# Seven banks for gate and up in the second FFN, a shorter wait for Q, an earlier addition of x

### What does this kernel compute?

```python
x = _layernorm(x + _L0_attn_ref(x, ...))
x = _layernorm(x + _L0_ffn_ref(x, ...))    # ternary weights, hidden 2048
x = _layernorm(x + _L1_attn_ref(x, ...))
x = _layernorm(x + _L1_ffn_ref(x, ...))    # NF4 weights, hidden 1376

qkv = jnp.einsum('bsc,cf->bsf', x, Wqkv) + bqkv
attn = jax.nn.softmax(jnp.einsum('bqd,bkd->bqk', q, k) * scale, axis=-1)
return jnp.einsum('bqd,dc->bqc', jnp.einsum('bqk,bkd->bqd', attn, v), Wo) + bo

# _L1_ffn_ref, on weights rounded to the NF4 code in blocks of 64
gate = jnp.einsum('bsd,hd->bsh', x, dq1)
up = jnp.einsum('bsd,hd->bsh', x, dq2)
h = jax.nn.silu(gate) * up
return jnp.einsum('bsh,dh->bsd', h, dq3)
```

### What was edited?

In tiles 4 to 19 of the second FFN gate rotates over the four banks of X and up over Y[1], Y[2], Y[3]; waits are set to fit. Before the first down projection TensorE waits until the last three up tiles are read. In the second attention Q's copy by ScalarE moves ahead of the wait for the transposed weights, which now stands between it and the exponentials. VectorE adds the last batch's first-FFN sums to x after the first batch's maxima, ahead of K's and V's copies. The last stripe of w1 and w2 is split at tile 59 in place of 62.

```diff
-W12_AT = (15, 20, 27, 33, 40, 48, 54, 62)
+W12_AT = (15, 20, 27, 33, 40, 48, 54, 59)
...
+DEEP0, DEEP1 = 4, 2 * NT1 - 2
+
+
+def deep(l, n):
+    return l == 1 and DEEP0 <= n < DEEP1
...
-        def gate_ps(n):
-            return X[(2 * n) % 4]
-
-        def up_ps(n):
-            return X[(2 * n + 1) % 4]
+        def gate_ps(l, n):
+            return X[n % 4] if deep(l, n) else X[2 * n % 4]
+
+        def up_ps(l, n):
+            return Y[1 + n % 3] if deep(l, n) else X[(2 * n + 1) % 4]
...
             act.wait_ge(v_bq, 2)
             act.wait_ge(nf.stt, STEPS0)
+            q_evac(1, 0)
+
             act.wait_ge(s_wt, 32 * NSTR)
-            q_evac(1, 0)
             for b in range(B):
                 exps(1, b)
...
+            def wait_up(l, n):
+
+                if lo_on_pool(l, n):
+                    pe.wait_ge(ff[l].h, n + 1)
+                else:
+                    wait_lo(pe, l, n)
+
...
                 if n < 2:
                     pe.wait_ge(a.exp, 4 * (B - 1) + 2 * n + 1)
+                elif deep(l, n) and n in (DEEP0 + 1, DEEP0 + 3):
+
+                    wait_up(l, DEEP0 - 2 if n == DEEP0 + 1 else DEEP0 - 1)
+                elif deep(l, n):
+                    pe.wait_ge(f.silu, n - 3 if n >= DEEP0 + 4 else DEEP0 - 1 if n == DEEP0 else DEEP0)
+                elif l == 1 and n in (DEEP1, DEEP1 + 1):
+
+                    pe.wait_ge(f.silu, DEEP1 - 3 if n == DEEP1 else DEEP1 - 1)
                 else:
+
                     pe.wait_ge(f.silu, n - 1)
...
                 if n < 2:
                     pe.wait_ge(a.exp, 4 * (B - 1) + 2 * n + 2)
-                elif lo_on_pool(l, n - 2):
-                    pe.wait_ge(f.h, n - 1)
+                elif deep(l, n) and n < DEEP0 + 3:
+                    pe.wait_ge(a.y_rd, 4 * (B - 1) + 2 + n % 3)
+                elif l == 1 and n in (DEEP1, DEEP1 + 1):
+
+                    pe.wait_ge(f.silu, DEEP1 - 2 if n == DEEP1 else DEEP1)
                 else:
-                    wait_lo(pe, l, n - 2)
+                    wait_up(l, n - 3 if deep(l, n) else n - 2)
...
                         if t == 0:
                             pe.wait_ge(r_lo, 1)
                             pe.wait_ge(s_wt, 32 * (NSTR + 4))
+                            for n in range(DEEP1 - 3, DEEP1):
+                                wait_up(1, n)
...
             for b in range(B):
                 maxima(1, b)
+                if b == 0:
+                    add_x(B - 1, range(TT))
                 if b:
                     y_evac(1, b - 1)
...
                     v_evac(1, b + 1)
-                    if b == 0:
-                        add_x(B - 1, range(TT))
                     pt_copy(1, b)
```

More of the change, by code:

```diff
@@ L294, in build @@
         XT = (3, 2, 0, 1)
-        def gate_ps(n):
-            return X[(2 * n) % 4]
-        def up_ps(n):
-            return X[(2 * n + 1) % 4]
+        def gate_ps(l, n):
+            return X[n % 4] if deep(l, n) else X[2 * n % 4]
+        def up_ps(l, n):
+            return Y[1 + n % 3] if deep(l, n) else X[(2 * n + 1) % 4]
         def last_ps(h):
-            return (Y[TT - 1], gate_ps(N1 - 1))[h][:, 0:256]
+            return (Y[TT - 1], gate_ps(1, N1 - 1))[h][:, 0:256]
         s_bcol = sem("s_bcol")
@@ L419, in hidden_in @@
         def hidden_in(l, n):
-            return sring[:, n % 2, :] if lo_on_pool(l, n) else up_ps(n)[:, :]
+            return sring[:, n % 2, :] if lo_on_pool(l, n) else up_ps(l, n)[:, :]
         def wait_xt(eng, k):
@@ L795, in silu @@
                     wait(act, f.h, n - 1)
-                act.activation(sring[:, n % 2, :], gate_ps(n)[:, :], ACT.Silu, scale=sc).then_inc(f.silu, 1)
+                act.activation(sring[:, n % 2, :], gate_ps(l, n)[:, :], ACT.Silu, scale=sc).then_inc(f.silu, 1)
             def hi0(n):
@@ L1094, in gate_up @@
                 for i, (w, x) in enumerate(ops[0]):
-                    m = pe.matmul(gate_ps(n)[:, :], w, x, start=(i == 0), stop=(i == len(ops[0]) - 1))
+                    m = pe.matmul(gate_ps(l, n)[:, :], w, x, start=(i == 0), stop=(i == len(ops[0]) - 1))
                 m.then_inc(f.g_mm, 1)
@@ L1098, in gate_up @@
                     pe.wait_ge(a.exp, 4 * (B - 1) + 2 * n + 2)
-                elif lo_on_pool(l, n - 2):
-                    pe.wait_ge(f.h, n - 1)
+                elif deep(l, n) and n < DEEP0 + 3:
+                    pe.wait_ge(a.y_rd, 4 * (B - 1) + 2 + n % 3)
+                elif l == 1 and n in (DEEP1, DEEP1 + 1):
+                    pe.wait_ge(f.silu, DEEP1 - 2 if n == DEEP1 else DEEP1)
                 else:
-                    wait_lo(pe, l, n - 2)
+                    wait_up(l, n - 3 if deep(l, n) else n - 2)
                 for i, (w, x) in enumerate(ops[1]):
-                    m = pe.matmul(up_ps(n)[:, :], w, x, start=(i == 0), stop=(i == len(ops[1]) - 1))
+                    m = pe.matmul(up_ps(l, n)[:, :], w, x, start=(i == 0), stop=(i == len(ops[1]) - 1))
                 m.then_inc(f.u_mm, 1)
@@ L1392, in silu_up @@
                 dve.wait_ge(f.silu, n + 1)
-                STT(out=hidden_in(l, n), in0=up_ps(n)[:, :], scalar=sc, in1=sring[:, n % 2, :], op0=ALU.mult,
+                STT(out=hidden_in(l, n), in0=up_ps(l, n)[:, :], scalar=sc, in1=sring[:, n % 2, :], op0=ALU.mult,
                     op1=ALU.mult).then_inc(f.h, 1)
@@ L1401, in hidden_lo @@
                 hi, lo = (hring[n % 3], lring[n % 3]) if l == 0 else hidden1(n // NT1, n % NT1)
-                TTo(lo, up_ps(n)[:, :], hi, ALU.subtract).then_inc(f.lo_d, 1)
+                TTo(lo, up_ps(l, n)[:, :], hi, ALU.subtract).then_inc(f.lo_d, 1)
             def steps(which):
```

### Where does the old version spend its time?

How to read it: one execution, slowest core, us unless ns; L and a number is a source line. 1 busy time by engine, 2 the same in 40 slices (tenths; PEclk the granted TensorE clock), 3 DMA queues, 4 the chain that set the end, 5 groups by cost and what they waited for, 6 DMA issues and landing times.

```text
span 896.5 us, 11029 instructions
## 1 busy us (share of the span) xinstructions
PE 861.9 (96%) x4017; PEld 413.1 (46%) x4017; DVE 601.5 (67%) x870; ACT 487.9 (54%) x614; POOL 356.6 (40%) x197
## 2 busy tenths in 40 slices
PE   7999999999999998999989999988999999999996
PEld 4556444444444433444545544433444444444444
DVE  1377978898999889898846767879731532233255
ACT  4778776866887677777634434887720322022110
POOL 0554634779668848786570202355500000000000
PEclk9999999999999999999999999998999999999999
DMA  8960711142344221522320000223110111000101
GB/s 347 415 253 1 304 65 45 25 102 54 57 97 74 83 55 66 121 37 64 80 56 1 1 1 1 56 68 68 33 32 1 24 25 48 0 1 1 48 38 57
DMA packets 84149, 65.08 MB, mean 73 GB/s; under 512 B 75392, under 2 KB 76416, under 8 KB 81280
## 3 DMA queue, kind: packets, MB, share of 16 engines
q1 hardware_dynamic: 83520, 63.34, 24.3%
q10 hardware_dynamic: 576, 1.05, 0.4%
HBM read 42.09 MB, written 4.19 MB: 52 GB/s over the span
## 4 chain that ended last, share of the span: by engine, by line
PE 61%; DVE 16%; ACT 7%; DVEq 6%; issue 5%; POOL 4%; DMA 1%; SPq 0%; ACTq 0%; POOLq 0%
PE bank L1104 13%; PE bank L1095 13%; PE bank L1191 12%; DVEq L1414 4%; PE bank L980 4%; DVE big L1413 4%; PE bank L1163 3%; PE bank L1013 3%; PE bank L1055 3%; DVE sring L1393 3%; PE bank L1032 3%; PE bank L992 2%; DVE w_reg L1375 2%; POOL attn L647 1%; ACT attn L762 1%
## 5 line engine op out<-in xcount | busy, mean ns | idle before, releaser
L1104 PE MATMUL bank<-x_reg,big 128*128 128x512 f16 x1040 | 244.7, 382 | 9.6 <-DVE attn L1402 5.9
L1095 PE MATMUL bank<-x_reg,big 128*128 128x512 f16 x1040 | 243.1, 380 | 0.0
L1104 PEld LDWEIGHTS bank<-x_reg,big 128*128 128x128 fp8e4 (+1 forms) x1040 | 101.8, 98 | 135.2 <-DVE attn L1402 7.9
L1095 PEld LDWEIGHTS bank<-x_reg,big 128*128 128x128 fp8e4 (+1 forms) x1040 | 102.0, 98 | 126.1 <-issue 5.8
L647 POOL TENSOR_TENSOR attn<-sring,attn 128x512 f16<-128x512 f32 x64 | 114.2, 1786 | 83.8 <-ACT attn L806 82.8
L1163 PE MATMUL bank<-big,attn 128*128 128x512 fp8e4 x512 | 122.5, 382 | 7.4 <-POOL attn L647 5.6
L796 ACT ACTIVATE sring<-bank,g_sc 128x512 f32<-128x512 f32 x108 | 73.1, 677 | 97.8 <-PE bank L1095 91.0
L1413 DVE TENSOR_TENSOR big<-big,attn 128x1408 f32<-128x1408 f32 x42 | 81.0, 1928 | 1.2
L1163 PEld LDWEIGHTS bank<-big,attn 128*128 128x128 f16 x512 | 49.5, 98 | 69.9 <-POOL attn L647 9.1
L628 POOL TENSOR_SCALAR attn<-big 128x1408 uint8<-128x1408 f32 x36 | 65.7, 1824 | 29.9 <-ACT attn L780 19.0
L806 ACT ACTIVATE attn<-sring 128x512 f16<-128x512 f32 x64 | 40.0, 625 | 63.1 <-DVE sring L1393 60.4
(11 more groups left out here) (173 smaller groups left out, 1105.9 us busy)
## 6 DMA issues: line engine op xcount, KB each, us to landing
big<-w_in SPq DMA_DIRECT2D x24, 704.0 KB, 5.2
big<-gate_T_in SPq DMA_DIRECT2D x4, 1024.0 KB, 12.1
big<-up_T_in SPq DMA_DIRECT2D x4, 1024.0 KB, 21.9
x_nat<-x_nat_in SPq DMA_DIRECT2D x4, 1024.0 KB, 22.1
big<-down_T_in SPq DMA_DIRECT2D x4, 1024.0 KB, 19.5
x_reg<-x_T_in SPq DMA_DIRECT2D x3, 1024.0 KB, 19.8
out<-x_nat SPq DMA_DIRECT2D x3, 1024.0 KB, 3.9
x_reg<-x_T_in ACTq DMA_DIRECT2D x4, 256.0 KB, 6.0
```

Source lines behind the costliest of these rows:

```text
L1095: m = pe.matmul(gate_ps(n)[:, :], w, x, start=(i == 0), stop=(i == len(ops[0]) - 1))
L1104: m = pe.matmul(up_ps(n)[:, :], w, x, start=(i == 0), stop=(i == len(ops[1]) - 1))
```

### How fast was the old version?

| | |
|---|---|
| time, median of 3 runs | 898.96 us (898.93 to 899.0) |
| the profiled execution's own time | 898.34 us |
| its span | 896.5 us |
| TensorE matmul busy | 861.9 us (96%) |
| VectorE busy | 601.5 us (67%) |
| ScalarE busy | 487.9 us (54%) |
| GpSimd busy | 356.6 us (40%) |
| mean granted clock of TensorE | 0.991 of full speed |

### Did it help?

Change in run time: -0.49%.

| | before | after |
|---|---|---|
| time, median of 7 runs | 899.0 us (898.55 to 901.63) | 896.52 us (893.12 to 896.9) |
| the profiled execution's own time | 898.34 us | 896.74 us |
| its span | 896.5 us | 894.9 us |

The ratio of the times is 0.9951, 95% interval 0.9936 to 0.9966: faster, but by 3 to 6 us in that interval (2.5 us by the medians) where 10.6 us were forecast.

What follows compares the result with a forecast made beforehand. TensorE, busy for 96% of the span, was taken to bound the kernel. Attention 5.6 us plus banks 5.2 us made 10.8, rounded down to 10.6: 888.4 us, range 885.0 to 892.5.

Steps and rivals of the forecast that it cites:

- 5.6 us were forecast: Second attention: Q's copy, the earlier addition of x and the stripe at tile 59 together give about 5.6 us.
- the banks let TensorE stand one tile further ahead: Second FFN: tile 11's low half releases up 14, not up 13, worth 24 matmuls or about 5.2 us.
- The down projection then starts earlier by as much, just behind w3's last transposition.: Second FFN: the down projection starts about 5.2 us earlier, just behind the last transposition of w3.
- its reasons for ending slower: Earlier stripe stalls VectorE 3 us, idle time moves, early down projection waits for w3: 901.5 us; chance of slower 0.03.
- The slow clock after the wait stays.: Second FFN: after waiting for a low half, twelve matmuls still take 5.30 us instead of 2.75; no gain counted.
- Q's copy gives 4.0 us less 0.6 us for the late maxima: Second attention's start: 2.25 us idle and 1.73 us of slow scores go, less about 0.6 us as scale_y delays maxima.
- the earlier addition of x gives its 2.86 us: Second attention, ahead of P times V: TensorE's 2.86 us idle comes back nearly whole, VectorE being free before K arrives.
- the stripe at tile 59 costs 0.6 us: End of first FFN: the earlier stripe loads the full VectorE by 1.62 us, taken as a 0.6 us loss.

### Why was the prediction wrong?

The kernel became faster, but by 2.5 us (898.96 and 899.0 us before, 896.52 us after) and not by the 10.6 us forecast; 888.4 us had been forecast. The main cause is the wait for w3's last transposition ahead of the second FFN's first down projection, and the lower clock that follows it. With the change TensorE idles there for 4.12 us and then takes 31.46 us instead of 28.67 us, 6.9 us in all, more than the 5.71 us that the banks bring. With gate and up of the next batch's first tile moved into that gap the kernel took 889.55 us. With w3's last stripe split one tile earlier, TensorE's order unchanged, it took 890.81 us, and the idle time was 0.87 us. The second, smaller cause is that the attention brought 3 to 4 us where 5.6 us were forecast. With the banks alone it took 900.15 us where the kernel before took 900.35 us.

- **That the banks let TensorE stand one tile further ahead, 5.2 us.** Right in mechanism and nearly in size. The same low half, that of tile 11, released up 14 instead of up 13, VectorE's schedule only shifted along with the attention, and up of tile 21 came 5.71 us earlier beside the attention's share. The half microsecond beyond the forecast is mostly slow clock that was shorter in this execution (4.45 us for the twelve matmuls behind the wait instead of 5.30 us); that is luck.
- **"The down projection then starts earlier by as much, just behind w3's last transposition."** This step failed. The end of the transpose instructions on the queue (658.09 us before) was taken for the landing, and even behind that end there were only 3.4 us of room for the 5.2 us forecast. The last one was issued at 656.3 us and landed about 3.7 us later, at 660.0 us, while TensorE arrived at 661.48 us. So 1.5 us of room stood against a gain of 5.7 us, and the banks didn't bring the landing forward: the last issue moved to 653.3 us, by the attention's share alone. Before, VectorE's product ahead of the last split had waited 3.35 us for TensorE's up of tile 19; but ScalarE's SiLU, which it needs too, ended within 0.1 us of it (651.18 and 651.28 us), and with the banks the same product waits 3.31 us for that SiLU. The prediction had the wait among its reasons for ending slower, with a chance of 0.03, and at nothing in its sum.
- **"The slow clock after the wait stays."** True of the wait for tile 11's low half, but the new wait brought its own: with a granted clock of 0.50 from 657 to 662 us, the down projection took 2.79 us longer. With no idle time there the down projection took 28.67 us.
- **That Q's copy gives 4.0 us less 0.6 us for the late maxima.** Mis-sized. Both the 2.25 us of waiting and the 1.73 us of slow scores went away, but the new wait for the first exponential was 2.17 us. 0.89 us of it are the late maxima, put at 0.6 us. The rest, 1.28 us, the step missed: it is the load of the table for Exp. Q's copy had been late enough for the load to run right behind it, ahead of the first maximum; with the wait for the weights moved between, it came after that maximum. With the table loaded early the wait was 0.89 us and the kernel took 894.43 us. The Trainium skill's page "ScalarE: Activation LUTs", section "What ACT_TABLE_LOAD costs", gives about 1283 ns for a load; the trace agrees with 1.28 us.
- **That the earlier addition of x gives its 2.86 us.** Right; the wait is gone. The addition itself grew from 3.95 to 6.04 us, all of it beside GpSimd's additions of the bias (454.85 to 471.40 us), and had just room enough: K's copy followed it at 464.21 us, and V's copy then still waited 1.72 us for V's matmuls. The more of it lies beside GpSimd's additions, the longer it takes: 3.95 us with 2.2 us of it beside them before, 5.23 us with 4.1 us in the kernel with the banks alone. The page "SBUF — State Buffer", section "SBUF: two separate sides", of the Trainium skill says that VectorE with two SBUF inputs and a GpSimd instruction that reads SBUF lock each other out of a shared port pair; the longer times agree, but no run here took GpSimd's work away.
- **That the stripe at tile 59 costs 0.6 us, as VectorE is full there.** Mis-sized, and by another path: TensorE waited 1.28 us for a low half that GpSimd makes, and GpSimd was late because ScalarE had its part of the split (1.36 us) ahead. VectorE's part did grow, from 1.62 to 2.57 us, but began after GpSimd had begun that low half. With the stripe back at tile 62, though, the kernel took 896.54 us: in the profiled execution the time won was lost at the next wait, where the clock fell.

So the attention brought 2.97 us between the two profiled executions, or 3.6 us without the 0.63 us by which the changed kernel was late already at 381 us, instead of 5.6 us. With the attention's part alone the kernel took 896.18 us, as little as with the whole change.

### What carries over to other kernels?

More buffers let the fast engine run ahead only as far as the next thing that it needs from the others. Go to that place, and set the landing of the transfer (its issue and the time to landing), not the end of the instruction that issued it, against the new time of arrival. A wait on TensorE costs its length and often slow clock behind it (here 0 to 2.8 us behind waits of 2.2 to 4.1 us), so work that is ready anyway is well placed there. When a wait is moved between two ScalarE functions, look where the table load goes.

### What was not expected of the hardware?

After the same wait of 3.61 us for tile 11's low half, the next twelve matmuls took 5.30 us with tile 22 moved, 4.45 us in the changed kernel and 2.76 us with the table loaded early. The granted clock was 0.50 (610 to 616 us), 0.66 (611 to 616 us) and 1.00 (611 to 617 us). The first two kernels run the same instructions up to there. So the clock's price behind one and the same wait varies between executions, from nothing to 2.5 us. That is of the order of the spread of the changed kernel's own runs, 893.12 to 896.9 us; that it causes the spread was not tested. After 0.87 us of idle time and after 0.89 us no fall was seen.
